# Four of eight attention weight tiles transposed in 32x32 blocks by VectorE and carried through HBM

## The diff under test

In images 1 to 7 tiles 0 and 1, and in images 0 to 6 tiles 4 and 5, are no longer transposed on TensorE. For these, 28 of 64:

- VectorE transposes each 32x32 block of the scaled tile into a block tile (`turn_blocks`), in the slot and place where `et_lo` stood.
- SyncE writes the block tile to a tensor in HBM, waits for it, and reads it back with four transfers, one for each 32 rows, so that every block lies on its partitions; it comes to the place of ETL as raw float32.
- ScalarE copies that to ETH (`moved_hi`), for tiles 0 and 1 after the exp of slots 4 and 5, for tiles 4 and 5 in slot 0 of the next image.
- GpSimd subtracts in place to give ETL (`moved_lo`), ahead of the scaling in slots 4 and 5, and in slot 0 of the next image.

The third step of the first half's values goes from slot 0 of the next image to the end of its own, E has five tiles and not four (three used in turn, two for blocks), ETL has another order of columns, and the load of ANH and ANL is issued in slot 2 of the first image.

```diff
+        def e_tile(t):
+            n = (0, 1, 2, 0, 1, 2, 0, 1)[t]
+            return E[:, n * N:(n + 1) * N]
+        FIRST_HALF, SECOND_HALF = (0, 1), (4, 5)
+        MOVED = FIRST_HALF + SECOND_HALF
+        def moved(b, t):
+            return (is_later(b) and t in FIRST_HALF) or (b_is_not_last(b) and t in SECOND_HALF)
...
+        away = nc.dram_tensor("away", (len(MOVED), 4, 32, 4, 2 * P), F32)
...
+            def move_tiles(b):
+                for t in MOVED:
+                    if moved(b, t):
+                        place = away[MOVED.index(t)]
+                        sp.wait_ge(s["v_tb"], move(b, t) + 1)
+                        sp.dma_start(place.rearrange("a j g n -> (a j) (g n)"), block_tile(t))\
+                            .then_inc(s["d_away"], 16)
+                        sp.wait_ge(s["d_away"], 16 * move(b, t) + 16)
+                        for g in range(4):
+                            sp.dma_start(raw_tile(t)[32 * g:32 * g + 32, :]
+                                         .rearrange("p (a n) -> p a n", a=4),
+                                         place[:, :, g].rearrange("a j n -> j a n"))\
+                                .then_inc(d_back[t], 16)
...
             def values(b, h, c, pv=PV_BANK):
                 if c == 0:
-                    pe.wait_ge(s["v_lo"], 16 * b + 8 * h + 8)
+                    pe.wait_ge(s["v_lo"], 2 * turn(b, 4 * h + 4))
+                    if moved(b, (FIRST_HALF or (8,))[0] if h == 0 else SECOND_HALF[0]):
+                        pe.wait_ge(s["g_lp"], move(b, 4 * h + 4))
...
-                    if prev and t == 0:
-                        values(p, 0, 2)
...
-                        if t >= 2:
+                        if t >= 2 and not moved(b, t - 2):
                             transposes(b, t - 2)
...
                 if cur:
                     transposes(b, 6)
+                    values(b, 0, 2)
...
+            def moved_hi(b, t):
+                act.wait_ge(d_back[t], 64 * b + (64 if t in SECOND_HALF else 0))
+                act.activation(eth_rows(t), raw_rows(t), ACT.Copy).then_inc(s["a_hp"], 1)
...
+                    if prev and cur and t == 0:
+                        for i in SECOND_HALF:
+                            moved_hi(p, i)
...
+                    if cur and t - 4 in FIRST_HALF and moved(b, t - 4):
+                        moved_hi(b, t - 4)
...
+            def turn_blocks(b, t):
+                dve.wait_ge(s["g_scl"], TILES * b + t + 1)
+                if is_later(b) or move(b, t) > 1:
+                    dve.wait_ge(s["d_away"], 16 * move(b, t) - 16)
+                dve.transpose(block_tile(t).rearrange("p (g j n) -> p j g n", g=4, j=TILES),
+                              e_tile(t).rearrange("p (j g n) -> p j g n", g=4, j=TILES))\
+                    .then_inc(s["v_tb"], 1)
...
+            def moved_lo(b, t):
+                pool.wait_ge(s["a_hp"], move(b, t) + 1)
+                low = ETL[:, t * N:(t + 1) * N].rearrange("p (s j n) -> p s j n", s=4, j=TILES)
+                TT(low, raw_rows(t), eth_rows(t).bitcast(F32), ALU.subtract)\
+                    .then_inc(s["g_lp"], 1)
...
+                    if prev and cur and t == 0:
+                        for i in SECOND_HALF:
+                            moved_lo(p, i)
+                    if cur and t - 4 in FIRST_HALF and moved(b, t - 4):
+                        moved_lo(b, t - 4)
                     if cur:
                         scale(b, t)
```

More of the change, by code:

```diff
@@ L222, in attention_filter_kernel @@
         VH, VL = sb("VH", [P, TILES, P], F32R), sb("VL", [P, TILES, P], F32R)
-        E = sb("E", [P, 4 * N])
+        E = sb("E", [P, 5 * N])
         ETH = sb("ETH", [P, 2 * TILES * HALF], F32R)
@@ L263, in attention_filter_kernel, with b_is_not_last, is_later, turns_before @@
         PS = ctx.enter_context(nc.psum_tensor("PS", [P, 8 * HALF], F32))
+        def e_tile(t):
[5 more added lines that the diff above has]
+            return (is_later(b) and t in FIRST_HALF) or (b_is_not_last(b) and t in SECOND_HALF)
+        def b_is_not_last(b):
+            return not isinstance(b, int) or b < B - 1
+        def is_later(n):
+            return not isinstance(n, int) or n > 0
+        def turns_before(b):
+            return (TILES - len(MOVED)) * b + len(FIRST_HALF) if is_later(b) else 0
+        def turn(b, t):
+            return turns_before(b) + sum(not moved(b, i) for i in range(t))
+        def moves_before(b):
+            return len(MOVED) * b - len(FIRST_HALF) if is_later(b) else 0
+        def move(b, t):
+            return moves_before(b) + sum(moved(b, i) for i in range(t))
+        def block_tile(t):
+            n = MOVED.index(t) % 2
+            return E[:, (3 + n) * N:(4 + n) * N]
+        def raw_tile(t):
+            return ETL[:, t * N:(t + 1) * N].bitcast(F32)
+        def raw_rows(t):
+            return raw_tile(t).rearrange("p (s j n) -> p s j n", s=4, j=TILES)
+        def etl_rows(h):
+            return ETL[:, h * TILES * HALF:(h + 1) * TILES * HALF]\
+                .rearrange("p (s j n) -> p s j n", s=16, j=TILES)
+        def eth_rows(t):
+            h, i = t // 4, t % 4
+            return ETH[:, :].rearrange("p (h j m) -> p h j m", h=2, j=TILES)\
+                [:, h, :, i * P:(i + 1) * P].rearrange("p j (s n) -> p s j n", n=32)
         eye = MISC[:, M_EYE:M_EYE + P]
@@ L298, in late @@
             return nc.alloc_sbuf_tensor_at(name, shape, F32, offset=base + 4 * column)
-        A_XTF, A_HNH, A_HNL, A_QH, A_E, A_ETL = 0, N, 2 * N, 3 * N, 9 * N, 21 * N
+        A_XTF, A_HNH, A_HNL, A_QH, A_E, A_ETL = 0, N, 2 * N, 3 * N, 9 * N, 22 * N
         SYF = late("SYF", [P, F_END], A_XTF)
@@ L323, in attention_filter_kernel @@
             p_gx a_gx p_rt a_rt p_r3 a_r3 p_v3 a_v3 v_gf p_vt a_vth v_vtl
+            v_tb d_away a_hp g_lp
             a_kbh p_kh a_kh2 g_kx p_z v_o""".split()
         s = {n: sem(n) for n in names}
+        d_back = {t: sem(f"d_back{t}") for t in MOVED}
         d_kxx = [sem(f"d_kxx{n}") for n in range(B)]
+        away = nc.dram_tensor("away", (len(MOVED), 4, 32, 4, 2 * P), F32)
         block = ctx.enter_context(nc.Block())
@@ L357, in xt_half @@
             return XTF[:, k * HALF:(k + 1) * HALF].rearrange("p (j c) -> p j c", c=P)
-        def is_later(n):
-            return not isinstance(n, int) or n > 0
         @block.sync
@@ L377, in _, with tokens @@
                 sp.dma_start(X[:, b * N:(b + 1) * N], x_v[b]).then_inc(s["d_xs"], 16)
-            with sp.Fori(1, B) as b:
+            def tokens(b):
                 sp.wait_ge(s["g_hl"], 2 * b)
@@ L381, in _ @@
                     .then_inc(s["d_xt"], 16)
+            def move_tiles(b):
[11 more added lines that the diff above has]
+                                .then_inc(d_back[t], 16)
+            move_tiles(0)
+            with sp.Fori(1, B - 1) as b:
+                tokens(b)
+                move_tiles(b)
+            tokens(B - 1)
+            move_tiles(B - 1)
             sp.wait_ge(s["g_vl"], 2 * B)
@@ L475, in transposes @@
                     if is_later(b) or t > 0:
-                        pe.wait_ge(s["v_lo"], 2 * (TILES * b + t) + k - 1)
+                        pe.wait_ge(s["v_lo"], 2 * turn(b, t) + k - 1)
                     for j in range(4):
-                        c0 = (t % 4) * N + (4 * k + j) * P
+                        c0 = (4 * k + j) * P
                         ins = pe.transpose(bank(ET_BANK + k)[:, j * P:(j + 1) * P],
-                                           E[:, c0:c0 + P], eye)
+                                           e_tile(t)[:, c0:c0 + P], eye)
                     ins.then_inc(s["p_tr"], 1)
@@ L496, in values @@
                     for n, (a, r) in enumerate(passes(VH[:, j, :], VL[:, j, :],
-                                                      ETH[:, e0:e0 + HALF], ETL[:, e0:e0 + HALF])):
-                        ins = mm(bank(pv), a, r, j == 0 and n == 0, j == TILES - 1 and n == 2)
+                                                      ETH[:, e0:e0 + HALF], etl_rows(h)[:, :, j])):
+                        o = bank(pv)
+                        if n == 1:
+                            o = o.rearrange("p (s n) -> p s n", n=32)
+                        ins = mm(o, a, r, j == 0 and n == 0, j == TILES - 1 and n == 2)
                 if c == 3:
@@ L548, in analysis @@
                 features(0, bank(MISC_BANK))
-                pe.wait_ge(s["v_lo"], 2 * (TILES * b + 6) + 1)
+                pe.wait_ge(s["v_lo"], 2 * turn(b, 6) + 1)
                 features(1, bank(ET_BANK))
@@ L708, in image @@
                             features(0, bank(LAST_U_BANK))
+                        if cur:
+                            values(b, 0, 1)
                         if prev:
                             x1_transposes(p, 1)
-                        if cur:
-                            values(b, 0, 1)
                 if cur:
                     transposes(b, 6)
+                    values(b, 0, 2)
                     if nxt:
```

(38 more changed lines are left out.)

## The computation

```python
hn = groupnorm(x) * norm_w + norm_b              # 16 groups
q, k, v = conv1x1(hn, wq, bq), conv1x1(hn, wk, bk), conv1x1(hn, wv, bv)   # (b, 128, 1024)
att = einsum('bci,bcj->bij', q, k) * c ** (-0.5)
att = softmax(att, axis=2)                       # (b, 1024, 1024)
out = einsum('bcj,bij->bci', v, att)
x = x + conv1x1(out, wp, bp)
```

## Where the time went without the edit

| what | value |
|---|---|
| time, median of 3 runs | 403.71 us (403.44 to 403.87) |
| span of the profiled execution | 402.1 us |
| busy: PE / PE weight load | 384.7 us (96%) / 316.9 us (79%) |
| busy: DVE / ACT / POOL | 287.2 (71%) / 242.4 (60%) / 207.7 us (52%) |
| granted TensorE clock | full in every slice of the span |
| chain that ended last | PE 75%, DVE 9%, ACT 8%, issue 5%, DMA 1%, POOL 1% |
| DMA traffic | 22.76 MB, mean 57 GB/s |
| scores, transposes and values | 148 to 184 us: PE busy 35.93 of 36 us, DVE 29.72, ACT 23.21, POOL 21.40 |

### Profiler output for the unedited kernel

One profiled execution on the slowest core, in us unless ns is written; L12 is line 12 of the kernel. 1 busy time (PEld: TensorE's weight loads), 2 busy tenths in 40 slices (PEclk: granted clock), 3 DMA queues, 4 the chain that ended last, 5 costly groups with the idle time before them and its releaser, 6 DMA issues.

```text
span 402.1 us, 6805 instructions
## 1 busy us (share of the span) xinstructions
PE 384.7 (96%) x2237; PEld 316.9 (79%) x2237; DVE 287.2 (71%) x555; ACT 242.4 (60%) x446; POOL 207.7 (52%) x151
## 2 busy tenths in 40 slices
PE   4969999999999999999999999999999999989996
PEld 2547688888888888888888888888888766679996
DVE  3769788869895989598868968885977434206564
ACT  1468667747774777566765756774776247464440
POOL 0076737825781587267636744682575131057560
PEclk9999999999999999999999999999999999999999
DMA  4910230010001001000100010001001335026786
GB/s 112 360 57 2 92 145 0 2 52 0 0 10 42 0 0 52 0 0 0 52 0 0 0 52 0 0 0 54 2 0 27 104 91 115 2 52 158 198 220 210
DMA packets 7647, 22.76 MB, mean 57 GB/s; under 512 B 1808, under 2 KB 2576, under 8 KB 7408
## 3 DMA queue, kind: packets, MB, share of 16 engines
q0 software_dynamic: 1952, 9.13, 9.7%
q1 hardware_dynamic: 4384, 12.77, 8.9%
q10 hardware_dynamic: 1296, 0.66, 0.6%
HBM read 14.17 MB, written 4.19 MB: 46 GB/s over the span
## 4 chain that ended last, share of the span: by engine, by line
PE 75%; DVE 9%; ACT 8%; issue 5%; DMA 1%; POOL 1%; DVEq 0%; ACTq 0%
PE PS L400 58%; PE PS L480 9%; PE PS L538 5%; ACT E L877 3%; PE PS L525 2%; DVE ETL L1176 2%; DVE NMX L1161 1%; ACT ETH L886 1%; DVE XTF L1125 1%; DVE HNL L1188 1%; DMA MISC<-in_misc 1%; ACT HNH L860 1%; DVE T L1198 1%; DVE GS L1094 0%; ACT E L908 0%
## 5 line engine op out<-in xcount | busy, mean ns | idle before, releaser
L1476 POOL TENSOR_TENSOR E<-E,RI 128x1024 f32<-128x1024 f32 x64 | 124.7, 1948 | 104.6 <-DVE RI L1166 104.6
L877 ACT ACTIVATE E<-PS,NMX 128x1024 f32<-128x1024 f32 x64 | 71.5, 1118 | 43.4 <-DVE NMX L1161 43.3
L886 ACT ACTIVATE ETH<-PS 128x512 fp32r<-128x512 f32 x128 | 69.6, 597 | 35.3 <-PE PS L480 34.9
L1161 DVE TENSOR_REDUCE NMX<-PS 128x1 f32<-128x1024 f32 x64 | 77.9, 1217 | 14.6 <-PE PS L400 14.5
L1176 DVE TENSOR_TENSOR ETL<-PS,ETH 128x512 fp32r<-128x512 f32 x128 | 82.0, 682 | 4.6 <-ACT ETH L886 3.8
L480 PE MATMUL PS<-MISC,E 128*128 128x128 f32 x512 | 67.4, 274 | 3.7 <-POOL E L1476 2.7
L480 PEld LDWEIGHTS PS<-MISC,E 128*128 128x128 f32 x512 | 58.7, 140 | 15.0 <-POOL E L1476 5.9
L400 PE MATMUL PS<-ETH,VH 128*128 128x512 f32 x128 | 54.2, 423 | 0.2 <-DVE ETL L1176 0.2
L400 PE MATMUL PS<-ETH,VL 128*128 128x512 f32 x128 | 50.3, 393 | 0.0
L400 PE MATMUL PS<-ETL,VH 128*128 128x512 f32 x128 | 50.0, 391 | 0.0
L400 PE MATMUL PS<-KH,QH 128*128 128x512 f32 x128 | 41.5, 405 | 1.7 <-ACT E L877 1.2
(11 more groups left out here) (187 smaller groups left out, 705.8 us busy)
## 6 DMA issues: line engine op xcount, KB each, us to landing
XTF<-in_xt SPq DMA_DIRECT2D x8, 512.0 KB, 3.3
GX<-X POOLq DMA_DIRECT2D x8, 512.0 KB, 4.6
X<-in_x SPq DMA_DIRECT2D x7, 512.0 KB, 8.0
out<-X SPq DMA_DIRECT2D x7, 512.0 KB, 4.7
ETH<-in_synh POOLq DMA_DIRECT2D x1, 1024.0 KB, 5.1
ETH<-in_gam POOLq DMA_DIRECT2D x1, 900.4 KB, 9.2
ANH<-in_anah POOLq DMA_DIRECT2D x1, 896.0 KB, 5.1
ANL<-in_anal POOLq DMA_DIRECT2D x1, 896.0 KB, 6.8
```

Source lines behind the costliest of these rows:

```text
L877: act.activation(E[:, (t % 4) * N:(t % 4 + 1) * N], s_bank(t), ACT.Exp, bias=NMX[:, t % 2:t % 2 + 1], accum_out=RS[:, t % 4:t % 4 + 1]).th ...
L886: act.activation(et[:, h, 4 * k:4 * k + 4, i * P:(i + 1) * P], bank(ET_BANK + k).rearrange("p (j n) -> p j n", j=4), ACT.Copy).then_inc(s[ ...
L1161: dve.tensor_reduce(NMX[:, t % 2:t % 2 + 1], s_bank(t), AX.X, ALU.max, negate=True)\
L1476: TT(e, e, RI[:, t % 4:t % 4 + 1].broadcast_to([P, N]), ALU.mult)\
```

## Forecast, written ahead of the run

It took a loop from exp through HBM, ScalarE and GpSimd as the bound: 40.5 us an image against 38.1, 2.4 us longer in six images, less 2 us in the first, about +12 us, shaded to 411 us, range 393 to 422.

## Measured

The kernel now needs 5.6% more time.

The changed kernel takes 426.43 us (426.2 to 426.7, four runs) against 403.58 us (403.44 to 403.87, four runs) for the kernel before: 1.056 times the time, 95% interval 1.055 to 1.058, so 22.85 us slower. The profiled execution has a span of 424.8 us, 22.7 us more than before. Two executions in what follows, one of the kernel before (484.05 us) and one with only tiles 0 and 1 moved (443.79 us), ran in a slower state at a lower granted clock and are left out of the times.

A forecast was written before the change was run, and what follows sets the result against it.

The forecast's parts named there:

- the first and the last image: Ends of the kernel: the first image, not waiting for the new loop, gives back 2 us, the last ones a little.
- slack that I can't see: Whole kernel: the summed loss of about +12 us was shaded for unseen slack, to a forecast of 411 us.
- if TensorE still set the pace: Whole kernel: 28 of 64 transposed tiles removed save 29.5 us, 4.2 us an image, giving 374 us.
- the other way out: New loop: round trip 6 us, subtraction 1.9 us; loop near 37 us, kernel about 396 us; chance of faster 0.27.
- The longer loop over exp, block transposition, HBM, ScalarE and GpSimd: Middle images: the new tiles' fixed path through the engines becomes the longer loop, 40.5 us an image against 38.1.
- GpSimd's queue, without a gap: One GpSimd queue: two subtractions at 2.5 us, three scalings at 1.9, VL 1.3, the power 0.6: 12.6 us.
- projections to the next first exp: From 156.40 to about 167.5, less 1.35 us of values that moved away: 9.75 us.
- the fifth: After GpSimd's queue: the transposes of tile 6 and the moved values step, 2.4 us.
- The second term: Way out through HBM and back: two transfers of 512 KB, the second in 1 KB pieces, estimated 8 us for both.

## Afterwards

### Why the prediction was wrong

The forecast was slower, 411 us with a range up to 422 us. The kernel became slower, but by 22.85 us where 7.4 us were forecast, and it left the range. The direction and the kind of the cause were right. Three terms of the sum failed: the end of an image, where the forecast left out two instructions on VectorE (XTF and T) and what waits for them; the first and the last image, which were to give time back and cost time; and a cut of nearly 5 us "for slack that I can't see", which had no row behind it.

**The main cause.** GpSimd's two new subtractions in slots 4 and 5, 2.4 us each, stand in its queue ahead of the scalings, of the value low part VL and of what follows. VL is made from the tile XTF, which VectorE may overwrite with the next image's normalised input only after VL. VL came late, so VectorE stood 3.09 us, and the instruction then took 2.37 us and not 0.79. Behind it stood T, the previous image's output, which TensorE transposes next, and the maximum of tile 7. The time from the seventh to the eighth exp of an image grew from 4.90 to 9.66 us, and these two delays of VectorE are 4.67 us of the 4.76. With seven eighths of just these two subtractions left out the kernel took 410.43 us, 16 us less, and with VL moved ahead of the second as well it took 400.99 us, a little less than before the change. With only tiles 4 and 5 on the new way, whose subtractions lie between two images, it took 406.73 us; with only tiles 0 and 1, 435.0 us.

**TensorE sets the pace, so removed transposes could bring 4.2 us an image.** This was where 374 us "if TensorE still set the pace" came from, and the other way out, 396 us, counted on part of it. TensorE was busy without a gap in the middle images, but little of what it loses comes back as time. From the first to the seventh exp an image took 21.85 us before, with TensorE busy all of it, VectorE 18.82 us and ScalarE 16.20 us. In the changed kernel it took 21.58 us with TensorE busy 19.87 us, at full clock in both. So of the 2.1 us of transposes of tiles 0 and 1 that left this stretch, 0.3 us came back as time, and TensorE got 1.7 us of gaps. The distances from one maximum on VectorE to the next stayed within 0.2 us of those before. Part of the reason is to be seen between the maximum of tile 2 and that of tile 3, where VectorE has no gap in the changed kernel:

```profile
139.93 1.20 DVE L1259 TENSOR_REDUCE NMX<-PS 128x1 f32<-128x1024 f32 x1
141.06 1.23 DVE L1281 STREAM_TRANSPOSE E<-E 128x1024 f32<-128x1024 f32 x1
142.21 1.24 DVE L1163 BATCH_NORM_STATS2 STAT<-X 128x6 f32 x2
...
143.73 0.88 DVE L1304 SCALAR_TENSOR_TENSOR T<-PS,BV,X 128x256 f32<-128x256 f32 x2
144.52 1.22 DVE L1259 TENSOR_REDUCE NMX<-PS 128x1 f32<-128x1024 f32 x1
```

The block transposition takes 1.24 us where the two subtractions that it replaced took 1.28, so that this distance is 4.6 us, as before (4.7). In the other slots VectorE also waits for ScalarE, and what holds them was not tested. With most of the two subtractions left out and VL moved, an image was only 0.9 us shorter than before the change.

**The longer loop over exp, block transposition, HBM, ScalarE and GpSimd.** Right in kind, and its sum was near: 40.5 us an image forecast, 41.12 measured, where 38.09 was the time before. Term by term, in image 3 (us; counted, as the forecast did, from 1.3 us after the start of an exp):

| stretch | forecast | measured |
|---|---|---|
| first exp to the end of the block transposition of tile 0 | 6.6 | 5.5 |
| way through HBM, until ScalarE takes the tile | 8 | 8.8 |
| high part on ScalarE | 1.1 | 1.1 |
| GpSimd's queue, without a gap | 12.6 | 12.0 |
| end of that queue to the next image's projections | 2.4 | 4.2 |
| projections to the next first exp | 9.75 | 9.6 |

The term that failed is the fifth. It held only the transposes of tile 6 and the moved values step, and those took 2.3 us. But TensorE transposes T before tile 6, T stands behind XTF on VectorE and ended only at 165.52, and so the transposes of tile 6 began 1.9 us after their scaling had ended (164.19). That is about 11 us over six images, and errors of 1.1 and 0.6 us the other way hid part of it. The second term is near by luck: not the transfers set its end but ScalarE's order. The write of tile 0 was issued at 142.32, its four reads at 144.98 to 146.72, each landing some 2.8 us later, so the tile was back at about 149.5 (an estimate from these rows); ScalarE took it behind the exp of slot 4, without a wait:

```profile
142.32 0.34 SPq L444 DMA_DIRECT2D away<-E  x1
...
144.98 1.74 SPq L448 DMA_DIRECT2D ETL<-away  x4
...
151.06 1.05 ACT L981 ACTIVATE ETH<-ETL 128x1024 fp32r<-128x1024 f32 x1
```

**GpSimd's times.** The new subtraction was forecast at 2.5 us and took 2.39 us, scalings 1.9 us as forecast. The forecast's other way out, a subtraction as cheap as a scaling and a round trip of 6 us, did not come. The Trainium skill, in "GPSIMD Engine Reference", Engine selection, puts GpSimd at about twice VectorE's time for operations with two inputs. The trace is somewhat below that: 2.39 us stand against 2 x 0.68 us for as many elements on VectorE (there with one input in PSUM), a factor of 1.75.

**XTF's collision.** Not in the forecast at all. XTF took 2.37 us and not 0.79 because a scaling had started on GpSimd just before it (162.29 against 162.37): it ended 0.55 us after the scaling did. Before the change XTF was first, and the scaling took 2.38 us and not 1.90. With VL moved and the subtractions short XTF was first again, and took 0.79 us. The Trainium skill, "SBUF — State Buffer", Who interferes with whom, states it as a lock: where a VectorE instruction of this kind uses both port pairs, the engine that starts first holds the shared pair for its whole instruction, and the other is blocked. The order of starts and of delays in these rows agrees with that.

**TensorE's clock.** Not in the forecast either. In the changed kernel TensorE stood 2.6 us for the low part of tile 1, and the granted clock of the next 2.8 us was 0.50, the 1.2 GHz level: about 1.2 us more. This was not the main cause: the way over T ended at the same moment, with that values step put one slot later the direct wait fell to 1.33 us and nothing was won, and with only tiles 0 and 1 moved the loss was there at full clock. It has a price where nothing hides it: with the first values step put one slot later TensorE stood 3.06 us for T, matmuls at the lower level followed, and the kernel took 434.95 us. In image 6 the stretch at the lower level was longer (0.57 for another 4 us), and that image took 42.03 us.

**The ends and the shading.** The first image was to give back 2 us; it cost 1.3. There the way through HBM did set the time: tile 5 was written only when the reads of tile 4 had been issued, and ScalarE stood 2.84 us for it, until 52.32, ahead of the first exp of the next image, whose maximum was ready at 51.83. Image 7 and what follows were to give a little back and cost 2.2 us. Images 1 to 6 cost 19.2 us (3.05 each, 3.9 in image 6) where 14.4 were forecast. With the shading of nearly 5 us, for which the runs showed no slack, these differences add up to about the 15.4 us between 7.4 and 22.85.

What stays open: the way over VL, XTF and T and the one over the first values step end together at 165.5 us, and no run cut the first while it left the second as it is. What keeps the first six slots at their old length is argued from rows. And no run took the way through HBM out; with all its transfers in place, but the subtractions short and VL moved, the kernel took 400.99 us, so that way is not the main part of the 22.85 us.

### What to carry to other kernels

An engine that is busy without a gap need not be the only one that sets the pace: before an operation is moved off it, look whether the next engine's queue, with its waits, is as long in the same slot, for then the removal wins little (here 0.9 us an image of 4.2). And work put on an engine that was busy 52% of the span is paid for by everything behind it in its queue: follow each later instruction of that queue (here VL) to who waits for it and to what stands behind that one, up to the next point where the engines meet. An instruction without haste belongs behind the urgent ones or into the gap between two images.

### What the runs showed of the hardware

- GpSimd and this one VectorE instruction delay each other whichever way the start falls: XTF (tensor_scalar, 128x1024, one float32 input in SBUF) took 0.79 us alone and 1.85 or 2.37 us when a GpSimd operation was running, each time until 0.55 us after that one's end; a scaling on GpSimd that started behind it took 2.38 us and not 1.90. Not every instruction does: the block transposition took 1.25 us beside a GpSimd subtraction (157.99, image 3) and 1.23 us without one.
- VectorE's transposition in 32x32 blocks of 128x1024 float32 took 1.24 us in the mean of 28.
- The way through HBM was short, and ScalarE waited for it 5.5 us in all: 512 KB out in 2.6 us in the median, each of the four transfers back in 2.8 us after its issue, and SyncE needed about 1.7 us to issue the four.
- A pause of TensorE of 2.6 us was followed by 2.8 us at the lower clock level; pauses of 1.1 to 1.3 us with only tiles 0 and 1 moved were not.
